# Feed-forward work moved a batch later, set-up stages interleaved, VectorE's small stages regrouped, in a fused attention and mixture layer

**Trace summary.** One profiled execution on the slowest core, in us unless ns is written; L12 is line 12 of the kernel. 1 busy time (PEld: TensorE's weight loads), 2 busy tenths in 40 slices (PEclk: granted clock), 3 DMA queues, 4 the chain that ended last, 5 costly groups with the idle time before them and its releaser, 6 DMA issues.

```text
span 2097.0 us, 40927 instructions
## 1 busy us (share of the span) xinstructions
PE 1872.3 (89%) x10854; PEld 1023.3 (49%) x10854; DVE 1595.2 (76%) x5475; ACT 1104.2 (53%) x2142; POOL 631.1 (30%) x848
## 2 busy tenths in 40 slices
PE   4887899999999999999999999999999999997776
PEld 2654455555445555455555554455545554453223
DVE  2235788888888788887888788887887788877883
ACT  2232455555665455565555556655555556554444
POOL 4463332233333223333333133333222333300000
PEclk9989999999999999999999999999999999998988
DMA  8413122233212222232122332122222321122101
GB/s 223 132 48 86 53 60 56 63 88 82 61 53 64 58 76 65 67 87 59 53 62 57 86 82 67 56 73 54 69 66 59 92 82 52 47 60 56 41 21 41
DMA packets 199392, 144.67 MB, mean 69 GB/s; under 512 B 60428, under 2 KB 186780, under 8 KB 199149
## 3 DMA queue, kind: packets, MB, share of 16 engines
q1 hardware_dynamic: 199148, 141.85, 24.6%
HBM read 90.59 MB, written 56.69 MB: 70 GB/s over the span
## 4 chain that ended last, share of the span: by engine, by line
PE 58%; DVE 14%; issue 12%; POOL 6%; ACT 4%; SPq 4%; DMA 1%; DVEq 0%; ACTq 0%; POOLq 0%
PE scores L1079 12%; PE rows L1023 9%; PE o_bank L1007 9%; PE scores L990 7%; PE bank L1090 7%; PE bank L1036 5%; DVE rows L1172 3%; DVE scores L1151 3%; PE bank L1108 3%; ACT probs L876 3%; PE scores L1081 3%; DVE maxima L1177 2%; SPq L601 2%; POOL rot L795 1%; POOL qk L788 1%
## 5 line engine op out<-in xcount | busy, mean ns | idle before, releaser
L876 ACT ACTIVATE probs<-scores 128x512 f32<-128x512 f32 (+1 forms) x1280 | 670.4, 555 | 497.5 <-DVE scores L1151 251.2
L1177 DVE TENSOR_REDUCE maxima<-rows 128x1 f32<-128x384 f32 (+4 forms) x896 | 473.8, 551 | 120.6 <-PE rows L1023 118.5
L990 PE MATMUL scores<-stack_q,stack_k 99*128 99x512 bf16 (+3 forms) x1536 | 432.9, 337 | 96.6 <-ACT probs L876 67.8
L1023 PE MATMUL rows<-stack_k,stack_q 96*128 96x256 bf16 (+3 forms) x2048 | 460.0, 292 | 44.2 <-issue 14.8
L1172 DVE CUSTOM_DVE_ANT_0 rows<-rows,near_rows 128x256 f32<-128x256 f32 (+1 forms) x1024 | 395.2, 431 | 87.3 <-PE rows L1023 85.3
L1151 DVE TENSOR_TENSOR scores<-scores,near_cols 128x256 f32<-128x256 f32 x768 | 323.2, 433 | 68.0 <-PE scores L990 66.4
L1023 PEld LDWEIGHTS rows<-stack_k,stack_q 96*128 96x128 bf16 x2048 | 170.8, 98 | 408.8 <-issue 146.7
L1007 PE MATMUL o_bank<-probs,v_aug 128*32 128x512 f32 (+3 forms) x3072 | 322.8, 508 | 6.1 <-ACT probs L876 6.1
L1079 PE MATMUL scores<-xn_t,w_cols 128*128 128x256 f32 x1024 | 288.1, 405 | 3.1 <-ACT others_t L922 3.1
L1090 PE MATMUL bank<-w_proj,act_t 128*128 128x256 f32 x1024 | 259.2, 389 | 11.4 <-DVE y L1207 9.7
L990 PEld LDWEIGHTS scores<-stack_q,stack_k 99*128 99x128 bf16 x1536 | 144.7, 99 | 227.9 <-ACT probs L876 146.4
(11 more groups left out here) (104 smaller groups left out, 1983.3 us busy)
## 6 DMA issues: line engine op xcount, KB each, us to landing
parts_d<-part SPq DMA_DIRECT2D x96, 256.0 KB, 2.3
stack_q<-parts_d SPq DMA_DIRECT2D x384, 64.0 KB, 2.6
stack_k<-parts_d SPq DMA_DIRECT2D x384, 64.0 KB, 2.6
x<-in_x_dram SPq DMA_DIRECT2D x32, 256.0 KB, 3.1
v_d<-v SPq DMA_DIRECT2D x32, 256.0 KB, 2.4
rest_d<-rest SPq DMA_DIRECT2D x32, 256.0 KB, 2.7
v_in<-v_d SPq DMA_DIRECT2D x32, 256.0 KB, 3.3
result<-rest_d SPq DMA_DIRECT2D x32, 256.0 KB, 3.9
```

Of the source, the lines that this page charges most:

```text
L876: act.activation(probs[:, (g * NS + s) % PROBS, h, 0:width], ring[(rings + ring_n[1]) % RING][:, 0:width], ACT.Exp, scale=float(D) ** -0.5 ...
L990: ins = pe.matmul(ring[(rings + ring_n[1]) % RING][:, c0:c0 + w], stack_k[g % 2][:, h, kb * P:(kb + 1) * P], stack_q[g % 2][:, h, q0:q0 + ...
L1023: ins = pe.matmul(tile[:, at:at + k1 - k0], stack_q[ag % 2][0:STACK, h, qb * P:(qb + 1) * P], stack_k[ag % 2][0:STACK, h, k0:k1], start=Tr ...
L1177: ins = dve.tensor_reduce(maxima[:, part, m:m + n], tile[:, at:at + n * w].rearrange("p (n w) -> p n w", w=w), AX.X, ALU.max)
```

**Timings so far.**

| what | value |
|---|---|
| median of 3 runs | 2100.35 us (2096.41 to 2103.63) |
| the profiled execution | 2098.83 us, its span 2097.0 us |
| PE busy | 1872.3 us (89%) |
| VectorE (DVE) busy | 1595.2 us (76%) |
| ScalarE (ACT) busy | 1104.2 us (53%) |
| GpSimd (POOL) busy | 631.1 us (30%) |
| HBM traffic | 90.59 MB read, 56.69 MB written |

**Reference program.**

```python
xn = layernorm(x)                      # x: (8, 1024, 256)
# attention, 16 heads of 16
q, k, v = heads(xn @ Wq + bq), heads(xn @ Wk + bk), heads(xn @ Wv + bv)
q, k = rotary(q), rotary(k)
att = softmax(causal((q @ k.T + bias(bucket(i - j))) / sqrt(16)))
a = (att @ v) @ Wp + bp
# feed-forward of 16 columns with 64 neurons each, one column chosen for each token
sim = l2norm(xn) @ l2norm(col_emb).T
gate = sigmoid(gelu(xn @ gate_w1 + gate_b1) @ gate_w2 + gate_b2)
logits = sim + gate
weights = onehot(argmax(logits)) * softmax(logits)
cols = gelu(einsum('bsd,cdn->bscn', xn, W_cols) + b_cols) * weights[..., None]
f = layernorm(cols.reshape(B, T, -1) @ proj_w + proj_b + xn) * ln_g + ln_b
return x + a + f
```

**Modification.**

`neurons` and `skip` now work on the chunk two groups ahead, and `columns` and `finish` on the chunk one group ahead, instead of five and four. The centred chunk and its transpose are therefore written to HBM (`kept_d`) and read back into `again` (`ffn_in`), and x is read a second time for the residual (`rest_in`). In the prologue the stages of consecutive chunks alternate (BETWEEN), only two chunks have their `neurons` and one its `columns` there, and the row maxima of group 0 are spread over it. `stats` and `center` run at the end of a group for the next group's chunk, `choose` and `tie` also move to the end, and `choice` and `mask_turn` to the start of the next group. GpSimd's rotary writes straight into `rot` in its final order. The v load has a stage of its own.

```diff
 BESIDE = {1: [('columns', 3)],
           2: [('widen', None), ('columns', 4)],
-          3: [('center', None)],
-          4: [('columns', 5)],
+          3: [('keep_rest', None)],
+          4: [('columns', 5), ('choice', None)],
...
+          8: [('mask_turn', None), ('ffn_in', None)],
-          10: [('skip', None)],
+          10: [('skip', None), ('rest_in', None)],
...
-          15: [('finish', None), ('qk_begun', 1)],
+          15: [('qk_begun', 1)],
...
-          23: [('qk_turn', 0), ('choose', None)],
-          25: [('left', 0), ('tie', None), ('middle', 0)],
-          26: [('choice', None), ('y_turn', 0)],
+          23: [('qk_turn', 0)],
+          25: [('left', 0), ('middle', 0)],
+          26: [('y_turn', 0)],
...
-          31: [('left', 1), ('mask_turn', None)],
+          31: [('left', 1)],
...
-OPENING = [("stats", None), ("columns", 0), ("columns", 1), ("columns", 2)]
+OPENING = [("columns", 0), ("columns", 1), ("columns", 2)]
...
+FIRST = ["stats", "center", "x_turn", "qk_begun 0", "qk 0", "qk_begun 1", "qk 1", "v 0", "v 1", "hidden", "gate"]
+BETWEEN = ["next center", "choose", "next x_turn", "qk_turn 0", "left 0", "middle 0", "later stats", "tie",
+           "next qk_begun 0", "next qk 0", "qk_turn 1", "left 1", "choice", "middle 1", "next qk_begun 1", "next qk 1",
+           "mask_turn", "next v 0", "next v 1", "next hidden", "next gate"]
...
-           ("neurons", (2, 1)), ("neurons", (3, 0)), ("neurons", (3, 1)), ("o_turn", 1), ("shift_turn", None)]
...
+           ("stats", None), ("choose", None), ("neurons", (2, 1)), ("neurons", (3, 0)), ("finish", None),
+           ("neurons", (3, 1)), ("tie", None), ("o_turn", 1), ("shift_turn", None), ("center", None)]
+FRONT = {"x_turn", "qk_begun", "qk", "v", "hidden", "gate", "choose", "tie", "qk_turn", "left", "middle"}
+FRONT_AHEAD = {"stats", "center"}
+FRONT_BEHIND = {"choice", "mask_turn"}
+FFN = {"ffn_in", "skip", "neurons"}
+FFN_LATER = {"columns", "y2_stats", "finish", "rest_in"}
...
         has_front = batch + (g + LEAD) // NC < B
-        has_later = batch + (g + LEAD - 1) // NC < B
+        has_ffn = batch + (g + 2) // NC < B
+        has_later = batch + (g + 1) // NC < B
...
+    for stage in FIRST:
+        add(stage, -LEAD)
...
+    between(-5, {})
+    between(-4, {"middle 1": [("load_q", -2, None), ("load_k", -2, None)],
+                 "next hidden": [("skip", -2, None)]})
+    pieces = [[(stage, -2, arg) for stage, arg in NEURONS[k:k + N_PIECES]] for k in range(0, len(NEURONS), N_PIECES)]
+    between(-3, {**dict(zip(("next x_turn", "next qk 0", "next qk 1", "next v 1"), pieces)),
...
+                        if g > -LEAD:
+                            sp.wait_ge(bank_drained[i], use + 2)
+                            alone(sp)
+                            sp.dma_start(kept_d[fb, c], kept[:, :, :]).then_inc(kept_out, 16)
...
+                    elif stage == "ffn_in":
+                        mb, mc, m = ffn_of(b, g, 2)
...
+                        sp.dma_start(again[:, :, :], kept_d[mb, mc]).then_inc(kept_in, 16)
+                    elif stage == "rest_in":
+                        mb, mc, m = ffn_of(b, g, 1)
...
+                        sp.dma_start(rest[:, :, :], x_v[mb, mc]).then_inc(x_again, 16)
...
+                        pool.tensor_tensor(r5[:, :, :, 0, :], q5[:, :, :, 1, :], turned(2), ALU.mult)
+                        pool.tensor_tensor(r5[:, :, :, 1, :], q5[:, :, :, 0, :], turned(1), ALU.mult) \
```

More of the change, by code:

```diff
@@ new lines @@
+NEURONS = [("neurons", (k, m)) for k in range(EM // N_PIECES) for m in range(N_PIECES)]
+FIRST = ["stats", "center", "x_turn", "qk_begun 0", "qk 0", "qk_begun 1", "qk 1", "v 0", "v 1", "hidden", "gate"]
+BETWEEN = ["next center", "choose", "next x_turn", "qk_turn 0", "left 0", "middle 0", "later stats", "tie",
+           "next qk_begun 0", "next qk 0", "qk_turn 1", "left 1", "choice", "middle 1", "next qk_begun 1", "next qk 1",
+           "mask_turn", "next v 0", "next v 1", "next hidden", "next gate"]
@@ new lines @@
+FINAL = [stage for stage in BETWEEN if stage.split()[0] not in ("next", "later")]
+CLOSING = [("load", None), ("load_v", None), ("neurons", (0, 0)), ("neurons", (0, 1)), ("pv", NS - 1), ("o_out", 1),
+           ("neurons", (1, 0)), ("neurons", (1, 1)), ("neurons", (2, 0)), ("shift", None),
+           ("stats", None), ("choose", None), ("neurons", (2, 1)), ("neurons", (3, 0)), ("finish", None),
+           ("neurons", (3, 1)), ("tie", None), ("o_turn", 1), ("shift_turn", None), ("center", None)]
@@ L200 @@
 NEEDS = {"qk_begun": "x_turn", "qk": "x_turn", "v": "x_turn", "hidden": "x_turn",
-         "project_begun": "y_turn", "project": "y_turn", "neurons": "mask_turn",
-         "y_turn": "o_turn", "y2_stats": "columns", "choose": "v"}
+         "project_begun": "y_turn", "project": "y_turn",
+         "y_turn": "o_turn", "y2_stats": "columns"}
 class Order:
@@ L275, in prologue, with add @@
     o = Order()
[L276 to L289, removed]
+    def add(stage, g):
+        stage, *arg = stage.removeprefix("next ").removeprefix("later ").split()
+        o.add(stage, g, int(arg[0]) if arg else None)
@@ new lines, in between @@
+    def between(g, beside):
+        for stage in BETWEEN:
+            at = g + {"next": 1, "later": 2}.get(stage.split()[0], 0)
+            if at < 0:
+                add(stage, at)
+            for stage, at, arg in beside.get(stage, []):
+                o.add(stage, at, arg)
+    for stage in FIRST:
+        add(stage, -LEAD)
+        if stage == "x_turn":
+            o.add("stats", -4)
+    between(-5, {})
+    between(-4, {"middle 1": [("load_q", -2, None), ("load_k", -2, None)],
+                 "next hidden": [("skip", -2, None)]})
@@ new lines, in prologue @@
+    pieces = [[(stage, -2, arg) for stage, arg in NEURONS[k:k + N_PIECES]] for k in range(0, len(NEURONS), N_PIECES)]
+    between(-3, {**dict(zip(("next x_turn", "next qk 0", "next qk 1", "next v 1"), pieces)),
+                 "middle 1": [("load_q", -1, None), ("load_k", -1, None)], "next gate": [("rest_in", -1, None)]})
+    early = len(EARLY) * GH
+    rows = [[("row", -1, row) for row in ALL_ROWS[k:k + 2]] for k in range(0, early, 2)]
+    between(-2, {**dict(zip(("choose", "left 0", "middle 0", "next qk 1", "next v 1", "next gate"), rows)),
+                 "middle 1": [("load", -2, None), ("load_v", -2, None)]})
@@ new lines, in prologue @@
+    plan = [(stage, int(arg[0]) if arg else None) for stage, *arg in map(str.split, FINAL) if stage not in FRONT_BEHIND]
+    plan += [("y2_stats", None), ("ffn_in", None), ("load", None), ("widen", None), ("finish", None)]
+    plan += [("skip", None), ("load_v", None), ("stats", None)] + NEURONS + [("center", None)]
+    for stage, arg in [("columns", k) for k in range(C_PIECES)]:
+        o.add(stage, -1, arg)
+    done = early
+    for at, (stage, arg) in enumerate(plan):
+        o.add(stage, 0 if stage in FRONT_AHEAD else -1, arg)
+        upto = early + (len(ALL_ROWS) - early) * (at + 1) // len(plan)
+        for row in ALL_ROWS[done:upto]:
+            o.add("row", -1, row)
+        done = upto
@@ L424, in layer_kernel @@
         skip_ready = sem("skip_ready")
+        kept_out = sem("kept_out")
+        kept_in = sem("kept_in")
+        x_again = sem("x_again")
         rest_ready = sem("rest_ready")
@@ L491, in chunk_of, with ffn_of @@
             n = g + LEAD
-            if g < 0:
+            if isinstance(b, int) and b < 0:
                 return n // NC, n % NC, n
             fb, c = b + n // NC, n % NC
+            return fb, c, fb * NC + c
+        def ffn_of(b, g, ahead):
+            m = g + ahead
+            if isinstance(b, int) and b < 0:
+                return m // NC, m % NC, m
+            fb, c = b + m // NC, m % NC
             return fb, c, fb * NC + c
@@ L640, in body @@
                         load_half(tb, tg, 1, K_PARTS, KC, stack_k, stack_in)
+                    elif stage == "load_v":
+                        tb, tg, ti = loaded_group(b, g)
+                        sp.wait_ge(v_out, (tb + 1) * (NC * 16))
+                        alone(sp)
                         wait(sp, v_aug_ready, ti)
@@ L662, in body @@
                                          parts[i][:, :, :]).then_inc(parts_out[i], 16)
-                    elif stage == "finish" and isinstance(n, int) and n == B * NC:
-                        store_rest(fb, c, n)
+                        if g == 1 - LEAD:
+                            load_near()
+                    elif stage == "ffn_in":
+                        mb, mc, m = ffn_of(b, g, 2)
+                        sp.wait_ge(kept_out, m * 16)
+                        alone(sp)
+                        wait(sp, moments2_ready, m)
+                        alone(sp)
+                        sp.dma_start(again[:, :, :], kept_d[mb, mc]).then_inc(kept_in, 16)
+                    elif stage == "rest_in":
+                        mb, mc, m = ffn_of(b, g, 1)
```

(54 more changed lines are left out.)

90 lines of the change are left out of this document (42 added, 48 removed).

**Forecast.** The prediction took TensorE to bound a full group (busy 57.20 of 59 us), but not the prologue or last groups. From 2100 us, less 62 (prologue), plus 11 (end), less 8 (groups between), it forecast 2041 us, range 2015 to 2075.

**Effect.** Run time went down by 2.9%.

The changed kernel takes 2040.84 us (median of 4 runs, 2031.02 to 2044.04) against 2099.88 us before on the same chip: a ratio of 0.9707, with a 95% interval of 0.9675 to 0.974. The profiled execution spans 2042.2 us, where that of before spans 2097.0 us; with 2044.04 us it was the longest of the four.

What follows compares the result with a forecast made beforehand.

Steps and rivals of the forecast that it cites:

- About 57 us leave the prologue, 5 us come from alternating.: Prologue: three sets of neurons (35.46 us) and columns (21.43 us) leave its serial order; alternating chunks wins 5 us more.
- the chunk without the network: Prologue: a chunk of 34 us would have 15 us left, against some 13 us of GpSimd work.
- 62 us forecast: Prologue: the total it would give back, about 57 us of moved network work and 5 us from alternating chunks.
- The end gives back about 11 us.: Groups 27 to 30: the moved sets add 4 us each to 28 and 29, 2 to 27, 1 to 30.
- The groups between gain 8 us, from VectorE's freed mid-group.: The 27 groups between: VectorE's stages moved to the closing stretch free it during scores and rows, 0.3 us a group.
- The added traffic costs nothing.: DMA: some 40 MB more finds the engines at a share of 0.26 and adds no time.
- The way to a slower kernel that the prediction named: Crowded group end and column choice delay biased scores, 2.5 us a group over 27 groups, near 2115 us; slower: chance 0.06.

**Why the prediction was right in its sum and wrong in its terms.**

**The main cause.** The kernel is faster because feed-forward work left the prologue, where nothing hides it, for the last groups, where TensorE was idle. The time to the end of group 0 fell by 53.0 us (282.6 to 229.6), and groups 27 to 30 took 13.2 us more. With one set of the network put back into the prologue that stretch took 20.9 us more and the last groups 6.7 us less, and the kernel 2069.76 us against 2040.84. Beside it stands a second cause: with the chunks of the prologue in series again the kernel took 2061.09 us, so alternating them (with the row maxima of group 0 begun earlier) is worth some 20 us.

**It survives only with the regrouped stages.** With the later network and the new prologue, but statistics, centring, normalisation and choice at their old places in each group, the kernel took 2097.12 us, as before the change. The later network makes GpSimd wait for the reloaded chunk and add the bias of the residual before the rotary, which starts 4.4 us later in a group (23.5 us from its start instead of 19.1, in group 5). Its last instruction then lies over VectorE's tie, three small instructions of the choice of a column. These 32-element instructions with two SBUF inputs took up to 1.5 us instead of 0.18, until GpSimd's ended (59.2 us over groups 1 to 26). The scores' bias stood behind them, and TensorE idled and got a lower clock. With VectorE's list untouched and GpSimd's 2.7 us of the normalisation alone moved away, tie took 14.5 us and the kernel 2057.55 us. That is some 40 of the 56 us; where the other 17 lie wasn't isolated.

The Trainium skill, in SBUF — State Buffer, section "Who interferes with whom", states that VectorE and GpSimd share a pair of SBUF ports as an exclusive lock for a whole instruction, taken by VectorE's instructions with two SBUF inputs, against a GpSimd instruction that reads SBUF, and by its 2-port modes. The traces agree: tie was held to the end of GpSimd's instruction, while VectorE's instructions on the rows and on the 256-wide scores, which read PSUM, had means of 431 and 432 ns in groups 1 to 26 with the small stages put back, the same as in the kernel before.

**"About 57 us leave the prologue, 5 us come from alternating."** This step failed in its split. With the same work gone but the prologue in series, the prologue got 26.3 us shorter (215.4 to 189.1), and alternating took off another 18.3 us. The split holds only in this order: with the chunks alternating, one set put back cost 20.9 us, and three at that price would be more than the whole 44.6 us. Alternating chunks with all of the network still there wasn't run. Group 0 gained 8.4 us besides, 6.05 us of them a wait of the first scores for the shift rows, issued behind 24 loads before and behind none now, which the prediction hadn't seen. The term that was mis-sized is the chunk without the network: 15 us were forecast by taking TensorE's network time off 34 us; it took 23.1 us. TensorE was busy for only 12.08 us of it, at a granted clock of 0.65, and its first four projections took 3.77 us instead of 1.73. GpSimd's rotary, 8.4 us before and 8.7 now, had been on the path all along. What surfaced is the chain that had run beneath the network's matmuls: last parts, statistics, centring and the transpose of the next chunk, 9.8 us from the end of the rotary to the next projection. The two errors lean opposite ways, and group 0 came on top: 62 us forecast, 53.0 us measured. That the total was met within 1 us (2041 against 2040.84) is luck, as none of its three terms was: -53.0 us for -62, +13.2 for +11, -14.6 for -8. In the traces they come to 54.8 us saved, with 0.4 us in group 31; the medians differ by 59.0.

**What held the start of the prologue back** was traffic: weights, x and the sheared bias kept the DMA engines at a share of 0.84 from 28 to 58 us, and TensorE stood still for 9.56 us at one place. With x loaded first the wait moved to the store of v (14.42 us), and the kernel took 2037.41 us, no clear difference.

**"The end gives back about 11 us."** It took 13.2 us more, for the reason forecast: idle time was filled, and in group 28 the clock rose from 0.86 to 0.97. The parts were off, though: groups of 48.4 to 50.1 us had been read as 55 us, from windows that weren't cut at the groups' ends. Groups 28 and 29, forecast 4 us longer each at near 59 us, took 4.4 and 3.5 us more and ended at 54.3 and 52.2 us. Group 27 took 6.2 us more (50.1 to 56.3) instead of 2, and group 30, forecast 1 us longer, got 0.9 us shorter.

**"The groups between gain 8 us, from VectorE's freed mid-group."** Groups 1 to 26 gained 14.6 us, but the reason was incomplete. TensorE's idle time there is the same before and after, 94.5 and 94.2 us, and the difference is in its busy time, 1472.3 to 1458.0 us for the same matmuls. (That idle time is 3.6 us a group; it had been taken for under 2 from one window.) What the regrouping really does isn't in that 8: put back as a whole it cost 56 us of the kernel. Most of it is the overlap that the later network brings: with the normalisation alone at the end of a group the kernel took 2060.56 us, 37 us less than with all small stages put back. The gain of 14.6 us itself wasn't isolated; groups 8 and 16 alone hold 8.0 us of it (66.1 to 61.5 and 65.2 to 61.8, at a granted clock of 0.95 and 0.97 before and 1.00 after), while most others differ by less than 1 us.

**"The added traffic costs nothing."** As DMA time this held (share 0.31 in groups 1 to 26). But GpSimd waits for the reload, 2.9 us in group 5, and that wait is most of the 4.4 us by which its rotary moved onto tie. The way to a slower kernel that the prediction named, scores delayed by the crowded end of a group, didn't come about: TensorE's matmuls waited 51.3 us for the exponentials in groups 1 to 26, against 54.6 before. The crowd does show in a smaller way, as TensorE's waits for VectorE's attention output `y` rose from 9.3 to 23.1 us there. The real risk was another engine's timing in mid-group.

**What to carry to other kernels.**

Work taken out of a serial stretch is worth its duration only as far as nothing was hidden behind it: ask what the other engines did meanwhile, and expect their chain to surface. When a change delays GpSimd, look at which of VectorE's SBUF-only instructions it now lies over; here three instructions of 0.18 us cost 1.7 us a group of 60 us (1613.0 against 1568.1 us for 26 groups). Test such a suspicion by moving the other engine's stage and leaving the list of the slow one untouched, and check in the trace that the stage did move.

**What the runs showed of the hardware.**

In the changed kernel a like hold is there, at another place: centring (VectorE, one SBUF tensor and per-partition scalars) took 2.25 us for two instructions at the end of group 1 instead of 0.8, beside GpSimd's part of the normalisation. Over groups 1 to 26 its instructions took 1142 ns on the mean; those of the kernel before took 406. There it was the normalisation's own instructions (`y2n`) that were held, 1056 ns instead of 406. That is 38 and 34 us more of VectorE's time, and TensorE idled for 94.2 and 94.5 us: the hold costs by where it stands in VectorE's list.

```profile
288.52 2.25 DVE L1302 TENSOR_SCALAR kept<-x,moments,rstd 128x256 f32<-128x256 f32 x2
```

```profile
287.87 1.41 POOL L815 TENSOR_TENSOR y2n<-y2n,gain 128x256 f32<-128x256 f32 x2
289.36 1.26 POOL L819 TENSOR_TENSOR rest<-rest,y2n 128x512 f32<-128x512 f32 x1
```

A stall of TensorE was paid twice here. With tie held, groups 1 to 26 had 25.5 us more idle time and also 19.4 us more busy time for the same matmuls, at a granted clock of 0.98 instead of 0.99.
